# Projecting half of Q beside the attention of the first row chunk, and scaling the transposed tiles on ScalarE

### Which function is being tuned?

```python
def attn(latents, gamma, beta, Wq, Wk, Wv, Wo):          # 16 heads of 64
    x = (latents - mu) * rsqrt(var + 1e-05) * gamma + beta
    q, k, v = x @ Wq, x @ Wk, x @ Wv                      # split into heads
    weights = softmax(q @ k.T / 8)                        # per head
    return (weights @ v) @ Wo                             # heads joined

def ffn(x, W_r, W_k, W_v, mu_r, mu_k):
    xr, xk = mu_r * x + (1 - mu_r) * x_prev, mu_k * x + (1 - mu_k) * x_prev
    return sigmoid(xr @ W_r.T) * (square(relu(xk @ W_k.T)) @ W_v.T)

x = latents
x = x + layernorm(attn(layernorm(x), ...))
x = x + layernorm(ffn(layernorm(x), ...))                 # latents: (8, 4096, 1024)
```

### What does the change do?

Chunks 0 to 3 keep their 24 units; chunks 4 to 7 have 16, for V and K alone. Their Q is projected in 16 blocks of 16 slots (two matmuls of 64 rows in each slot) in the two banks of `ps_bg`, 12 steps for a block, beside the 256 attention steps of chunk 0. VectorE copies each block out, SyncE stores it, and GpSimd squares it as before; the bias of the exponentials is made in three parts, the last one for chunks 4 to 7 at the start of chunk 1. Gamma and beta are put on each transposed tile by ScalarE (eight activations of 128x128 per tile), in place of VectorE's copy, the folding into the weights and the bias of the projections. Wv is loaded in two halves of columns, the units of V go by tile within a half, and the first four of a chunk wait each for its own tile. The bfloat16 copies of the four later weights, DMAs of GpSimd, move from chunks 0 to 3 to chunks 3 to 6.

```diff
+    QE = QC // 2
...
-        def norm_group(n, u):
-
-            at = {17: (n, 0), 21: (n, 1), 1: (n - 1, 2), 5: (n - 1, 3)}
-            return at[u] if u in at and at[u][0] >= 0 else None
-        NUNIT = QC * UNITS
+        def units(n):
+            return 3 * NP if n < QE else 2 * NP
+        UNIT = [(n, u) for n in range(QC) for u in range(units(n))]
+        unit_at = {b: i for i, b in enumerate(UNIT)}
+        NUNIT = len(UNIT)
+        SQ = ([b for b in UNIT if b[1] >= NP] + [(n, 2 * NP + o) for n in range(QE, QC) for o in range(NP)])
+        sq_at = {b: i for i, b in enumerate(SQ)}
+        SUMS = {}
+        for cn in range(QC):
+            if cn < QE:
+                SUMS.update({(cn, 17): (cn, 0), (cn, 21): (cn, 1), (cn + 1, 1): (cn, 2), (cn + 1, 5): (cn, 3)})
+            else:
+                SUMS[cn, 13] = (cn, 0)
+                if cn + 1 < QC:
+                    SUMS[cn + 1, 1] = (cn, 1)
+        GROUPS = ([SUMS[b] for b in UNIT if b in SUMS] + [(QC - 1, 1)]
+                  + [(cn, grp) for cn in range(QE, QC) for grp in (2, 3)])
+        group_at = {b: i for i, b in enumerate(GROUPS)}
+        def slot_free(i):
+            if i < NP:
+                return None
+            n, u = SQ[i - NP]
+            return 4 * group_at[n, (u - NP) // 4] + (u - NP) % 4 + 1
+        def xT_at(n):
+            return (n % 2 if n < QE else 2 + n - QE) * CT * 512
+        def tile_steps(n):
+            return units(n) // 4
+        QFIRST = [12 + 60 * c + o for c in range(QC - QE) for o in (0, 16, 31, 46)]
+        QSUM = [12 + 60 * c + 13 for c in range(1, QC - QE)] + [NK + 4]
...
+            def q_store(b):
+                n, j = QE + b // 4, b % 4
+                e.wait_ge(s_qdv, b + 1)
+                e.dma_start(out=qt_h[2 * j * 128:(2 * j + 2) * 128, n * 512:(n + 1) * 512]
+                            .rearrange("(u p) s -> p u s", p=128),
+                            in_=kq_sb[:, 2 * j * 512:(2 * j + 2) * 512].rearrange("p (u s) -> p u s", s=512)
+                            ).then_inc(d_qs[j], 16)
             for idx in range(NPAIR):
                 qc, pj = idx // NP, idx % NP
                 ch = qc - 1
                 if idx + 1 < NP:
-                    e.wait_ge(d_kqs[idx + 1], 16 * 2 * QC)
+                    e.wait_ge(d_kqs[idx + 1], 16 * (QC + QE))
                 if idx + 1 < NPAIR:
                     kv_load(idx + 1)
...
+                for b, first in enumerate(QFIRST):
+                    if first // KT == idx:
+                        q_store(b)
+                if idx == NP:
+                    e.wait_ge(s_bias, 3)
+                    for j in range(4):
+                        e.wait_ge(d_qs[j], 16 * (QC - QE))
...
+            for ec in range(EC):
+                for c in range(CT):
+                    wo = c * D + ec * 512
+                    e.dma_start(out=w_sb["wv"][:, wo:wo + 512],
+                                in_=w_h["wv"][c * 128:(c + 1) * 128, ec * 512:(ec + 1) * 512]).then_inc(d_wv[ec], 16)
+            for n in WEIGHTS[1:]:
...
+                        rstd_x(4 * (n + 1) + u // every + 1)
                     if u < NP:
-                        if n < 4:
-                            name, c = ("wo", "wrt", "wkt", "wvt")[n], o
+                        if 3 <= n < 7:
+                            name, c = ("wo", "wrt", "wkt", "wvt")[n - 3], o
                             e.dma_start(out=wb_h[name][c * 128:(c + 1) * 128, :],
                                         in_=w_h[name][c * 128:(c + 1) * 128, :]).then_inc(d_wb, 16)
                         continue
                     e.wait_ge(s_pjv, unit + 1)
-                    if n or u >= 2 * NP:
-                        e.wait_ge(s_nrm, n * 2 * NP + u - 2 * NP + 1)
+                    if slot_free(sq_at[n, u]):
...
...
-                        fold(WEIGHTS[ahead])
-                        e.drain()
                     e.wait_ge(s_pj, unit + 1)
                     if u >= NP:
-                        if n or u >= 2 * NP:
-                            use = 2 * n + u // NP - 1
-                            e.wait_ge(d_kqs[o], 16 * use)
-                            e.wait_ge(s_sq, n * 2 * NP + u - 2 * NP + 1)
-                        e.tensor_scalar_add(kq_sb[:, o * 512:(o + 1) * 512], bank,
-                                            bqk_sb[:, u - NP:u - NP + 1]).then_inc(s_pjv, 1)
+                        i = sq_at[n, u]
+                        if i >= NP:
+                            e.wait_ge(d_kqs[o], 16 * (i // NP))
+                            e.wait_ge(s_sq, i - NP + 1)
+                        e.tensor_copy(kq_sb[:, o * 512:(o + 1) * 512], bank).then_inc(s_pjv, 1)
...
+            def take_q(b):
+                n, j = QE + b // 4, b % 4
+                i = sq_at[n, 2 * NP + 2 * j]
+                e.wait_ge(s_qmm, b + 1)
+                e.wait_ge(s_sq, i + 1 - NP + 1)
+                if b < 4:
+                    e.wait_ge(d_kqs[2 * j], 16 * (QC + QE))
+                    e.wait_ge(d_kqs[2 * j + 1], 16 * (QC + QE))
+                else:
+                    e.wait_ge(d_qs[j], 16 * (b // 4))
+                e.tensor_copy(kq_sb[:, 2 * j * 512:(2 * j + 2) * 512], ps_bg[:]).then_inc(s_qdv, 1)
+            def q_step(g):
+                for b, first in enumerate(QFIRST):
+                    if g == first + 12:
+                        take_q(b)
+                for c, at in enumerate(QSUM):
+                    if g == at + 1:
+                        norm_max(QE + c, 2, ps_bg[:, 0:512])
+                        norm_max(QE + c, 3, ps_bg[:, 512:1024])
+                if g == QSUM[-1] + 1:
+                    bias_products(0, 1)
+                    bias_products(1, 1)
+                if g == QSUM[-1] + 3:
+                    bias_spread(2)
+                    bias_spread(3)
+                if g == QSUM[-1] + 6:
+                    bias_copy(8, 16, 3, ps_bg)
+                    for j in range(4):
+                        e.wait_ge(d_qs[j], 16 * (QC - QE))
...
+            def take_tile(t):
+                e.wait_ge(s_tr, t + 1)
+                xo = xT_at(t // 4) + t % 4 * 128
+                for c in range(CT):
+                    took = e.activation(xT_sb[:, xo + c * 512:xo + c * 512 + 128],
+                                        ps_t[t % 2][:, c * 128:(c + 1) * 128], AF.Identity,
+                                        bias=bet_sb[:, c:c + 1], scale=gam_sb[:, c:c + 1])
+                took.then_inc(s_trv, 1)
+            e.wait_ge(d_const, 4 * 16)
+            for t in range(4):
+                take_tile(t)
             for n in range(QC):
-                e.wait_ge(s_pjv, n * UNITS + NP)
-                vo = n % 2 * NP * 4 * VW
-                e.dma_start(out=v_h.rearrange("a p w -> p a w")[:, :, n * 4 * VW:(n + 1) * 4 * VW],
-                            in_=vst_sb[:, vo:vo + NP * 4 * VW].rearrange("p (a w) -> p a w", a=NP)
-                            ).then_inc(d_vs[n % 2], 16)
-                for u in range(NP, UNITS):
-                    unit, o = n * UNITS + u, u % NP
+                for u in range(units(n)):
+                    unit, o, every = unit_at[n, u], u % NP, tile_steps(n)
+                    if u % every == 2 and n + 1 < QC:
...
-                        for ec in range(EC):
-                            if ec:
-                                e.wait_ge(s_bvb, ec)
-                            for c in range(CT):
-                                mm = e.matmul(ps_f[:], betr_sb[:, c * 128:(c + 1) * 128],
-                                              w_sb[name][:, c * D + ec * 512:c * D + (ec + 1) * 512],
-                                              start=(c == 0), stop=(c == CT - 1))
-                            mm.then_inc(s_fold_mm, 1)
-                        e.wait_ge(s_fold, CT)
-                    if n == 0 and u in (NP - 2, 2 * NP - 2):
-                        ahead = u // NP + 1
-                        e.wait_ge(d_win[WEIGHTS[ahead]], 16 * CT)
-                        e.wait_ge(s_bvb, EC)
-                        for j in range((ahead - 1) * NP, ahead * NP):
-                            for c in range(CT):
-                                o0 = c * D + j % NP * 128
-                                mm = e.matmul(ps_f[:, j:j + 1], w_sb[WEIGHTS[ahead]][:, o0:o0 + 128],
-                                              betb_sb[:, c:c + 1], start=(c == 0), stop=(c == CT - 1))
-                        mm.then_inc(s_fold_mm, 1)
...
-                    if u == 0:
-                        e.wait_ge(s_trv, 4 * (n + 1))
-                    if n + 1 < QC and u % 6 == 2:
-                        give_tile(4 * (n + 1) + u // 6)
-                    if norm_group(n, u):
-                        norm_mm(*norm_group(n, u))
+                    if u < 4:
+                        e.wait_ge(s_trv, 4 * n + u + 1)
+                    if n + 1 < QC and u % every == 2:
+                        give_tile(4 * (n + 1) + u // every)
+                    if (n, u) in SUMS:
```

(191 more changed lines are left out.)

128 lines of the change are left out of this document (41 added, 87 removed).

### Where does the old version spend its time?

How to read it: one execution, slowest core, us unless ns; L and a number is a source line. 1 busy time by engine, 2 the same in 40 slices (tenths; PEclk the granted TensorE clock), 3 DMA queues, 4 the chain that set the end, 5 groups by cost and what they waited for, 6 DMA issues and landing times.

```text
span 2645.5 us, 53614 instructions; the slowest of 8 cores (2639.7 to 2645.5 us)
## 1 busy us (share of the span) xinstructions
PE 2416.1 (91%) x18386; PEld 1187.7 (45%) x18386; DVE 1287.1 (49%) x1718; ACT 2129.2 (80%) x2117; POOL 327.7 (12%) x527
## 2 busy tenths in 40 slices
PE   4999998888898999999999999999999999999977
PEld 2444443333444444444444444444444444444433
DVE  6666652222354246624662466246624662466246
ACT  0000004999999999999999999999999999999944
POOL 4454432000010001000100010001000100010013
PEclk9999999999999999999999999999999999999998
DMA  9866313211322243325342533243324332433232
GB/s 188 170 148 140 115 55 116 69 69 69 132 101 102 99 166 137 138 94 171 139 142 91 173 133 139 94 173 131 142 95 174 126 140 100 177 127 145 94 120 80
DMA packets 113383, 331.81 MB, mean 125 GB/s; under 512 B 9200, under 2 KB 41968, under 8 KB 96240
## 3 DMA queue, kind: packets, MB, share of 16 engines
q1 hardware_dynamic: 74288, 261.12, 28.5%
q0 software_dynamic: 12096, 41.97, 6.8%
q10 hardware_dynamic: 26752, 25.31, 3.1%
HBM read 286.28 MB, written 65.14 MB: 133 GB/s over the span
## 4 chain that ended last, share of the span: by engine, by line
ACT 50%; PE 34%; issue 8%; DVE 4%; DVEq 2%; DMA 1%; POOL 1%; ACTq 0%; POOLq 0%; SPq 0%
ACT exp_sb L970 48%; PE ps_o L1138 9%; PE ps_pj L1104 7%; PE ps_sc L1224 6%; PE ps_bg L1199 5%; PE ps_pj L1109 4%; PE ps_sc L1277 1%; ACT rt_sb L961 1%; DMA kt_h<-kq_sb 1%; PE ps_bg L1277 1%; DVE st L578 1%; PE ps_t L1048 0%; DVEq L579 0%; PE ps_n L1057 0%; DVEq L694 0%
## 5 line engine op out<-in xcount | busy, mean ns | idle before, releaser
L970 ACT ACTIVATE exp_sb<-ps_sc,bias_sb 128x1024 bf16<-128x1024 f32 x2048 | 2070.3, 1273 | 10.3 <-PE ps_sc L1224 9.7
L1138 PE MATMUL ps_o<-exp_sb,v_sb 64*65 64x512 bf16 x8192 | 1247.9, 378 | 1.2
L1224 PE MATMUL ps_sc<-q_sb,kT_sb 64*128 64x512 bf16 x4096 | 810.1, 381 | 136.7 <-ACT exp_sb L970 120.7
L1224 PEld LDWEIGHTS ps_sc<-q_sb,kT_sb 64*128 64x128 bf16 x4096 | 254.9, 93 | 844.5 <-issue 835.3
L1138 PEld LDWEIGHTS ps_o<-exp_sb,v_sb 64*65 64x65 bf16 x8192 | 528.5, 105 | 133.0 <-issue 53.2
L690 DVE COPY stage_sb<-ps_o 65x1024 f32<-65x1024 f32 x64 | 78.1, 1221 | 663.6 <-PE ps_o L1138 663.6
L970 ACT ACT_TABLE_LOAD x1 | 1.3, 1283 | 430.9 <-PE ps_sc L1224 430.9
L480 POOL TENSOR_SCALAR rs<-mv 128x1 f32<-128x1 f32 x112 | 27.7, 247 | 1908.7 <-DVE mv L580 1908.4
L707 DVE STREAM_TRANSPOSE bc_sb<-turn_sb 32x1024 f32<-32x1024 f32 x128 | 157.5, 1230 | 5.4
L1199 PE MATMUL ps_bg<-wr_sb,xrT_sb 64*128 64x512 bf16 x896 | 158.6, 379 | 0.2
L1199 PE MATMUL ps_bg<-wr_sb,at_sb 64*128 64x512 bf16 x896 | 157.2, 376 | 0.0
(11 more groups left out here) (151 smaller groups left out, 1531.1 us busy)
## 6 DMA issues: line engine op xcount, KB each, us to landing
v_sb<-v_h SPq DMA_DIRECT2D x64, 1040.0 KB, 10.5
kT_sb<-kt_h SPq DMA_DIRECT2D x64, 1024.0 KB, 8.3
x_sb<-x SPq DMA_DIRECT2D x63, 512.0 KB, 10.8
wr_sb<-wo_b SPq DMA_DIRECT2D x8, 2048.0 KB, 15.8
wr_sb<-wrt_b SPq DMA_DIRECT2D x8, 2048.0 KB, 18.0
x_h<-x_sb POOLq DMA_DIRECT2D x28, 512.0 KB, 3.3
wr_sb<-wkt_b SPq DMA_DIRECT2D x7, 2048.0 KB, 16.3
wr_sb<-wvt_b SPq DMA_DIRECT2D x7, 2048.0 KB, 11.5
```

The lines of the kernel that those rows point to most:

```text
L970: e.activation(exp_sb[:, eo:eo + 1024], ps_sc[:, bp:bp + 1024], AF.Exp, bias=bias_sb[:, k // KT:k // KT + 1], scale=0.125).then_inc(s_exp, 1)
L1138: mm = e.matmul(ps_o[0:65, r2 * 512:(r2 + 1) * 512], v_sb[lo:lo + 64, vo:vo + 65], exp_sb[lo:lo + 64, eo:eo + 512], start=(kt == 0 and not ...
L1224: mm = e.matmul(ps_sc[:, bp + r2 * 512:bp + (r2 + 1) * 512], kT_sb[lo:lo + 64, sl * S + kt * 128:sl * S + (kt + 1) * 128], q_sb[lo:lo + 64 ...
```

### What were the times without the change?

| | |
|---|---|
| runs: median (lowest to highest) | 2719.67 us (2646.75 to 2813.47) |
| profiled execution: time, span of the slowest core | 2647.12 us, 2645.5 us |
| PE busy | 2416.1 us (91%) |
| ACT busy | 2129.2 us (80%) |
| DVE busy | 1287.1 us (49%) |
| POOL busy | 327.7 us (12%) |
| chain that ended last | ACT 50%, PE 34%, issue 8%, DVE 4% |

### What was predicted before the run?

The prediction took TensorE to bound the projection and ScalarE the attention. Its terms, 58.7 + 13 + 6 + 14 + 4 - 4 - 7, gave about 85 us off 2647: 2562 us, range 2535 to 2620.

### What happened to the run time?

Faster: a run takes 2.6% less time than it did.

The changed kernel took 2576.7 and 2579.4 us, the kernel before 2646.8 and 2647.0 us; the ratio is 0.974, with a 95% interval of 0.9698 to 0.9782. (Executions of either kernel in which the cores of one die had a lower clock, 2719.67 and 2813.47 us before and 2778.5 to 2829.4 us after, are left out.) In the profiled executions the span of the slowest core went from 2645.5 to 2575.2 us, 70.3 us less.

What follows compares the result with a forecast made beforehand.

Steps and rivals of the forecast that it cites:

- The main cause: First part, paced by TensorE: 32 of 192 units leave it for chunk 0's attention, paced by ScalarE; 58.7 us saved.
- The size of that term: First part: 256 matmuls of Q at 0.23 us each leave it, 58.7 us saved.
- The copies: Copies of weights: 4 us lost in chunks of about 31 us; chunk 0's wait on stores of K loses some 6.
- The start: Start of projection: about 28 us instead of 41.4, behind the folding of beta and gamma; 13 us saved.
- The tiles on ScalarE: Before projection: four tiles scaled on ScalarE let it begin at about 28 us; no cost was charged.
- The waits at the chunk boundaries: Seven chunk boundaries: first units no longer wait for all four tiles, some 2 us each, 14 us saved.
- The cost beside the attention: Beside chunk 0's attention: waits at new hand-overs of the two banks and the late bias, 7 us lost.
- The end of the first part: End of the first part: the first bias is ready before the last unit, 4 us saved.

### Why was the prediction right, and which terms were mis-sized?

The forecast was 85 us off 2647, to 2562 us; the time fell by 67 to 70 us, to 2576.7 and 2579.4. The main cause was as forecast; the sizes of the other terms were off in both directions, so that they partly cancel.

**The main cause, right.** The forecast said that TensorE sets the pace of the projection and ScalarE that of the attention, so that units of Q taken from the first and put beside the second are nearly free there. With the Q of chunks 4 to 7 put back into the first part, and all else as changed, the kernel took 2617.2 us instead of 2576.7: the move is about 40 us of the 70 (37 by the ratios to the kernel before, which was timed beside each). It brings the first exponential forward by 49.7 us (403.5 to 353.8) and lengthens the stretch from the first to the last by 8.1 us.

**The size of that term, too large.** The forecast took 58.7 us for 32 units, from the busy time of their matmuls (0.23 us each), less 4 us for the copies of weights in the shorter chunks. On the chain a unit of eight matmuls is 1.73 us, so 32 are 55.4 us. And the shortened chunks did not shrink by all of it: 45.0 less 8 x 1.73 is 31.2 us. On the slowest core chunk 4 took 32.8 us and the next two together 70.0; on five other cores the three took some 32.4 us each.

**The copies, wrong in both places.** The forecast charged 4 us to the copies in chunks 4 to 6 and credited 6 us to freeing the stores of K in chunk 0. With the copies moved out of the whole first part, chunks 4 to 6 were 5.7 us shorter on the slowest core, but the time stayed at 2577.5 to 2579.6 us; five other cores had taken 97.1 to 97.5 us there with the copies in place, no more than without them. With them back in chunks 0 to 3 it rose to 2595.8 us: chunk 0 then takes 64.6 us instead of 45.3. So keeping the copies out of chunk 0, where the three projection weights are still coming in, is worth 16 to 19 us of the changed kernel. Against the kernel before it is less: there chunk 0 took 56.9 us with the copies in it. Why the changed kernel suffers more from them is open; it starts earlier, and its tiles stand behind ScalarE's issues of the stores. The copies do slow the stores: between 210 and 354 us a store of 128 KB of K landed after a median of 10.0 us with the copies beside it, and after 4.9 us without them. The Trainium skill, "DMA: Bandwidth & Descriptors", section "Queues, rings and completion order", says that each DMA engine goes round between the queues that have work for it, a packet at a time; the two medians fit that, and no run here shows the turns themselves.

**The start, too large.** The forecast began the projection at 28 us, 13 us earlier than the 41.4 us before; it began at 35.7. The folding of gamma and beta is gone, but GpSimd issues 32 loads of weights ahead of its first work on the tiles instead of 24, until 21.2 us instead of 17.1, and the first unit now stands behind the fourth tile of x, which landed at 32.0 us instead of 27.6. That is read from the two traces; no run isolated it.

**The tiles on ScalarE, no cost expected and none isolated.** Eight activations of 128x128 took 92.7 us over 32 tiles, 2.9 us for a tile, on an engine that had no arithmetic to do then. One takes 473 ns in the trace. The Trainium skill, "ScalarE: Activation LUTs", section "What ACT_TABLE_LOAD costs", gives 186 ns plus 0.833 ns for each element and some 93 ns for each operand that is a pointer; an estimate by that for 128 elements and two pointers is 479 ns, and the trace agrees. No run put the tiles back on VectorE, so that they are free is read from an idle ScalarE and not shown; on the slowest core a tile in chunk 5 started some 3 us late behind ScalarE's own issue of a store.

**The waits at the chunk boundaries, right.** Forecast at 2 us each; a chunk of 24 units went from 47.0 to 44.9 us. The first units of a chunk no longer stand behind all four tiles. No run changed this alone.

**The cost beside the attention, right in kind, a little too small.** Forecast 7 us for hand-overs and the late bias; measured 8.0 on the slowest core and 12.6 by the medians of the eight cores. With the projected Q left out altogether, first to last exponential was 2095.0 to 2097.5 us over the cores; with the Q blocks kept and only their squares and sums left out, 2095.8 to 2098.1; with all of it, 2104.7 to 2107.3. So the matmuls of Q are close to free, and the square sums with the late bias are paid: at each sum, TensorE stands still for a copy or a maximum by VectorE with scores only two steps ahead, and ScalarE loses some 2.2 us.

**The end of the first part.** The forecast gave 4 us for a bias that is ready early. What came instead is that the first pair's loads, once hidden behind 14 us of Q units, stand in the chain (10.3 us before the first scores). Loading K and Q ahead shortened this stretch by 2.5 us and no more, since the last units of K and the bias follow at once, and the time did not fall. From the second unit of chunk 7 to the first exponential it took 49.8 us before and 33.2 after; less the eight units of Q (13.8 us) that is 2.8 us won. Part of it is a side effect of the tiles: the load of ScalarE's table, 1.28 us, stood just before the first exponential (from 430.90 us) and now stands before the first tile (from 24.37 us).

**Where the difference lies, by stages.** The chain of waits of the kernel before has these marks, beside its first unit at 41.44 us and its first exponential at 432.2 us:

```profile
98.31 1.89 PE ps_pj L1109 x8
100.52 1.83 PE ps_pj L1109 x8
...
242.59 1.83 PE ps_pj L1109 x8
...
382.38 7.01 PE ps_pj L1109 x32
```

Against the changed kernel's 35.66, 83.01, 217.77, 320.57 and 353.8 us, the 78.4 us split into 5.8 at the start, 11.7 in chunk 0, 7.3 in chunks 1 to 3, 37.0 in chunks 4 to 6 and 16.6 from there to the first exponential. The forecast's terms, put into the same stages (each boundary with the chunk before it), are 13, 8, 6 and, for the last two together, 64.7 us. So it was 11 us too high where the chunks were shortened and 7 too high at the start, and 4 too low in chunk 0. Putting Q back costs about 40 us and putting the copies back up to 19; the two runs change one kernel in two ways, were not run together, and need not add up to the 70. The start and the chunk boundaries were not run alone.

### What carries over to other kernels?

A stage paced by one engine and a stage paced by another are worth mixing: the 55 us of matmuls moved here came back at 8 us on the slowest core and about 12 by the medians, and of that the matmuls themselves cost 1 to 2. What was paid were the short chains through other engines (copy, maximum, sum) that TensorE waits for in the middle of its program, so look at those hand-overs before the matmuls. Price a unit by its length on the chain rather than by its summed busy time, and look at where background copies meet a stage that is short of DMA: the same 32 copies cost 16 to 19 us from the first chunk on and nothing measurable three chunks later.

### What did the runs show of the hardware that was not expected?

ScalarE's issue of a DMA can hold the arithmetic behind it. In chunk 5 of the changed kernel, with the copies beside it, one issue of a 128 KB store took 3.42 us and a later one 6.60 us, and the tile behind the first started at 271.65 us, some 3 us later than behind an issue of 0.33 us. With the copies moved out of the first part, single issues there took 0.33 to 0.38 us. Busy DMA engines alone may not explain it: in chunk 0 of the changed kernel, at a DMA share of 0.86, single issues took 0.33 to 0.38 us too. The timeline of ScalarE in the changed kernel (the first row is of two issues and the time between them), and the second of these two in the chain of waits:

```profile
266.40 5.14 ACTq L1077 DMA_DIRECT2D kt_h<-kq_sb  x2
271.65 0.46 ACT L1054 ACTIVATE xT_sb<-ps_t,bet_sb,gam_sb 128x128 bf16<-128x128 bf16 x1 [8.44 <-issue]
...
272.46 6.60 ACTq L1077 DMA_DIRECT2D kt_h<-kq_sb  x1
```

```profile
268.13 3.42 ACTq L1077
```

A stretch in which the DMA engines are nearly full also differs from core to core in one and the same execution: the first exponential came between 346.1 and 353.8 us in the changed kernel, and between 346.1 and 361.7 us in the run without the square sums of the moved Q. With the copies out of the first part it came between 347.0 and 352.0 us. The metric takes the slowest core, so a few us saved later do not always show in the time.
